# Node front: the first normalisation's scale and constant row by two instructions per chunk

### What is the reference?

```python
def _L0_gnn_ref(x, edge_index, edge_weight, W1, b1, W2, b2):
    ...
    out = (1.0 + EPS) * x + agg
    h = jax.nn.relu(out @ W1 + b1)
    return h @ W2 + b2
...
x = _layernorm(x + _L0_gnn_ref(x, edge_index, edge_weight, L0_gnn_W1, L0_gnn_b1, L0_gnn_W2, L0_gnn_b2), axis=-1)
x = _layernorm(x + _L1_gnn_ref(x, edge_attr_128, edge_index, ...), axis=-1)
```

### What was edited?

The four instructions over one row group each (multiply by the group's scale, add the constant row) give way to one multiplication over the whole chunk, by the scales broadcast along the features, in place in `va`, and one addition of the constant row broadcast over the groups, into `vv`. A new semaphore `spreaded` orders the two; they are neighbours in VectorE's order.

```diff
-                def mix(c, j, s):
+                def stretch(c, j, s):
 
                     n, b = parts_of(c), s % 2
                     v.wait_ge(inverted, c + 1)
-                    for g in range(G):
-                        last = v.scalar_tensor_tensor(
-                            out=vv[0:n, s, g, :], in0=va[0:n, b, g, :], scalar=sd[0:n, b, g:g + 1],
-                            in1=env.h0[0:n, :], op0=ALU.mult, op1=ALU.add)
-                    last.then_inc(mixed, 1)
+                    v.tensor_tensor(va[0:n, b, :, :], va[0:n, b, :, :],
+                                    sd[0:n, b, :].rearrange("p (g a) -> p g a", a=1).broadcast_to([n, G, F]),
+                                    ALU.mult).then_inc(spreaded, 1)
+
+                def mix(c, j, s):
+                    n, b = parts_of(c), s % 2
+                    v.wait_ge(spreaded, c + 1)
+                    v.tensor_tensor(vv[0:n, s, :, :], va[0:n, b, :, :], spread(env.h0[0:n, :]), ALU.add)\
+                        .then_inc(mixed, 1)
...
-                pipeline(Steps(v, own), DC, NS, (3, invert), (4, invert2), (2, add), (3, mix), (4, mask), (2, sample),
+                pipeline(Steps(v, own), DC, NS, (3, invert), (4, invert2), (2, add), (3, stretch), (3, mix), (4, mask), (2, sample),
                          (3, sample2), (4, offset), (2, measure), (3, measure2))
```

More of the change, by code:

```diff
@@ L1612, in dense_front @@
         (filled, stored, masked, with_bias, turned, copied, hidden, relued, projected, added, measured,
-         rooted, measured2, rooted2, scaled, normed, grammed, one_col, own,
+         rooted, measured2, rooted2, scaled, normed, grammed, one_col, own, spreaded,
          sampled, inverted, mixed, sampled2, inverted2, zeroed, cols_in, keyed, keys_out, keys_in, bounded,
@@ L1616, in dense_front @@
             "filled* stored* masked with_bias turned copied hidden relued projected added measured rooted "
-            "measured2 rooted2 scaled normed grammed one_col own sampled inverted mixed sampled2 "
+            "measured2 rooted2 scaled normed grammed one_col own spreaded sampled inverted mixed sampled2 "
             "inverted2 zeroed cols_in keyed keys_out keys_in* bounded* bounds_out* rest_in rest_got rest_out")
@@ L1729, in invert @@
                     v.reciprocal(sd[0:n, b, :], sd[0:n, b, :]).then_inc(inverted, 1)
+                def stretch(c, j, s):
+                    n, b = parts_of(c), s % 2
+                    v.wait_ge(inverted, c + 1)
+                    v.tensor_tensor(va[0:n, b, :, :], va[0:n, b, :, :],
+                                    sd[0:n, b, :].rearrange("p (g a) -> p g a", a=1).broadcast_to([n, G, F]),
+                                    ALU.mult).then_inc(spreaded, 1)
                 def mix(c, j, s):
                     n, b = parts_of(c), s % 2
-                    v.wait_ge(inverted, c + 1)
-                    for g in range(G):
-                        last = v.scalar_tensor_tensor(
-                            out=vv[0:n, s, g, :], in0=va[0:n, b, g, :], scalar=sd[0:n, b, g:g + 1],
-                            in1=env.h0[0:n, :], op0=ALU.mult, op1=ALU.add)
-                    last.then_inc(mixed, 1)
+                    v.wait_ge(spreaded, c + 1)
+                    v.tensor_tensor(vv[0:n, s, :, :], va[0:n, b, :, :], spread(env.h0[0:n, :]), ALU.add)\
+                        .then_inc(mixed, 1)
                 def sample2(c, j, s):
```

### Where does the old version spend its time?

How to read it: one execution, slowest core, us unless ns; L and a number is a source line. 1 busy time by engine, 2 the same in 40 slices (tenths; PEclk the granted TensorE clock), 3 DMA queues, 4 the chain that set the end, 5 groups by cost and what they waited for, 6 DMA issues and landing times. The chain is left out here.

```text
span 5646.9 us, 71486 instructions
## 1 busy us (share of the span) xinstructions
PE 3773.7 (67%) x12675; PEld 2123.1 (38%) x12675; DVE 3284.2 (58%) x10412; ACT 2590.1 (46%) x4748; POOL 1827.3 (32%) x1826
## 2 busy tenths in 40 slices
PE   5614656664653334444366899897999898998763
PEld 1200235553432332333243455443444443444652
DVE  6914979996663444755423444477455585434874
ACT  0300335553344445733344444454555564565884
POOL 0051035553665771077642000043000241000437
PEclk8955989997786665666688999999999998998555
DMA  1232233333343334433364655487766686545873
GB/s 35 72 85 36 70 72 94 92 91 77 97 108 90 106 105 112 124 82 83 74 182 147 213 183 184 167 276 205 217 203 204 228 266 172 159 153 162 273 243 110
DMA packets 747455, 797.45 MB, mean 141 GB/s; under 512 B 217757, under 2 KB 446508, under 8 KB 747226
## 3 DMA queue, kind: packets, MB, share of 16 engines
q1 hardware_dynamic: 694012, 703.48, 41.4%
q0 software_dynamic: 53312, 92.60, 6.7%
HBM read 486.94 MB, written 312.74 MB: 142 GB/s over the span
## 5 line engine op out<-in xcount | busy, mean ns | idle before, releaser
L866 POOL DMA_INDIRECT gs_hs<-scratch_hr,gs_ix x208 | 222.1, 1068 | 1423.2 <-DMA gs_ix<-scratch_index 1375.4
L2452 PE MATMUL pbn_p<-pbn_y,l_w 128*128 128x512 f32 x1176 | 550.9, 591 | 0.0
L2483 DVE COPY pbn_z<-pbn_p 128x512 f32<-128x512 f32 (+1 forms) x294 | 202.8, 690 | 595.5 <-PE pbn_p L2452 595.3
L2403 ACT ACTIVATE pbn_y<-pbn_p,norm 128x512 f32<-128x512 f32 (+1 forms) x588 | 423.1, 769 | 183.5 <-PE pbn_p L2443 183.5
L2103 PE MATMUL gs_p<-gs_h,l_w1e 128*128 128x512 f32 (+1 forms) x784 | 363.0, 606 | 54.7 <-ACT gs_h L2115 29.8
L2443 PE MATMUL pbn_p<-pbn_h,l_w1e 128*128 128x512 f32 (+1 forms) x784 | 370.6, 596 | 19.1 <-ACT pbn_h L2388 19.1
L2589 POOL TENSOR_TENSOR rn_x<-rn_x,bias_rows 128x512 f32<-128x512 f32 x98 | 124.3, 1268 | 647.5 <-DMA rn_x<-scratch_x 647.4
L2452 PEld LDWEIGHTS pbn_p<-pbn_y,l_w 128*128 128x128 f32 x1176 | 223.1, 190 | 279.0 <-issue 270.7
L2145 DVE BATCH_NORM_STATS2 node_stats<-gs_p 128x512 f32 (+1 forms) x392 | 247.4, 682 | 107.1 <-PE gs_p L2103 107.1
L880 PE MATMUL df_pg<-df_x 128*128 128x129 f32 (+1 forms) x784 | 139.1, 331 | 193.4 <-ACT df_x L1817 193.4
L888 PE MATMUL rn_po<-wts,rn_h 128*128 128x128 f32 (+1 forms) x784 | 202.0, 439 | 93.3 <-ACT rn_h L2600 92.3
(11 more groups left out here) (486 smaller groups left out, 9762.4 us busy)
## 6 DMA issues: line engine op xcount, KB each, us to landing
scratch_zb<-pbn_z SPq DMA_DIRECT2D x194, 256.0 KB
scratch_hr<-pbn_r SPq DMA_DIRECT2D x194, 256.0 KB, 2.3
scratch_x<-e_xo SPq DMA_DIRECT2D x104, 256.0 KB, 2.9
df_x<-in_x SPq DMA_DIRECT2D x97, 256.0 KB
scratch_x<-df_x SPq DMA_DIRECT2D x97, 256.0 KB
pbn_x<-scratch_x SPq DMA_DIRECT2D x97, 256.0 KB
gs_zn<-scratch_zb SPq DMA_DIRECT2D x97, 256.0 KB, 5.9
pbn_z<-scratch_zb SPq DMA_DIRECT2D x97, 256.0 KB
```

The costliest lines, as they stand in the source:

```text
L866: pool.indirect_dma_start(out=out[:, g, :], out_offset=None, in_=table, in_offset=bass.IndirectOffsetOnAxis(ap=ix[:, g * NIX + k:g * NIX + ...
L2403: act.activation(y[:, s, k, 0:n], p1[s % 2][k][:, 0:n], ACT.Relu, scale=norm1[:, 0, k:k + 1], bias=norm1[:, 1, k:k + 1]).then_inc(own_a, o ...
L2452: last = pe.matmul(p2[s % 2][:, 0:n], env.w2[:, i, k, :], y[:, s, k, 0:n], start=k == 0, stop=k == 1)
L2483: v.tensor_copy(z2[:, s, 0:n], p2[s % 2][:, 0:n]).then_inc(written, 1)
```

### What were the times without the change?

| what | value |
|---|---|
| time, median of 3 runs | 5642.67 us (5641.8 to 5648.95) |
| the profiled execution, its own time | 5648.45 us |
| its span | 5646.9 us |
| VectorE busy over the span | 3284.2 us (58%) |
| first and last start of the four instructions of `mix` | 797.0 and 1358.3 us |
| stretch 1000 to 1150 us: VectorE busy | 135.60 us |
| same stretch: TensorE, ScalarE, GpSimd busy | 98.48, 79.97, 82.37 us |
| same stretch: granted TensorE clock | 0.92 |

### What was predicted before the run?

VectorE was taken to bound the node front: 0.69 + 1.0 + 0.69 = 2.39 us (as written) against 2.21 us, 0.18 us more a chunk, 17 us over 97 chunks. Forecast 5660 us, range 5628 to 5674 us.

### Faster or slower?

| | before | changed |
|---|---|---|
| time, median (8 runs each) | 5643.69 us (5636.18 to 5649.67) | 5659.99 us (5651.28 to 5662.15) |
| span of the profiled execution | 5646.9 us | 5658.5 us |
| first to last start of the second statistics (`sample2`) | 800.5 to 1359.3: 558.8 us | 799.9 to 1373.4: 573.5 us |
| the same over 97 steps from chunk to chunk | 5.76 us | 5.91 us |

What follows compares the result with a forecast made beforehand.

Steps and rivals of the forecast that it cites:

- VectorE sets the pace: Node front, 97 chunks of 5.8 us: VectorE idles only 0.55 us a chunk, so its work moves the end.
- About 1.0 us of the 2.21 us is a wait for what VectorE and GpSimd share: The four removed VectorE instructions hold it 2.21 us a chunk; unhindered by GpSimd's bias addition they take about 1.2 us.
- Unhindered, two are more work than four, by 0.2 to 0.3 us: Two added 128x512 VectorE instructions, about 0.69 us each, take 1.38 to 1.48 us a chunk without GpSimd in the way.
- GpSimd takes its turn at the gap between the two and holds up the second: GpSimd's bias addition starts 0.17 us into the multiplication, gets its turn after it and delays VectorE's addition by 1.0 us.
- The hold-up hides the dependence: VectorE's wait of about 0.1 us for the multiplication's result disappears beneath the 1.0 us wait for GpSimd.
- The size of the hold-up: VectorE's wait for GpSimd's bias addition, taken as the same 1.0 us a chunk with four instructions and with two.
- The rival, that the multiplication by four scales per partition doesn't exclude GpSimd,: GpSimd runs beneath the multiplication, leaving 0.65 us of wait: 2.03 us, 0.18 less a chunk, 5626 us; chance of faster 0.22.

### Why was the prediction right?

It forecast 5660 us, 17 us slower, and 5659.99 us was measured, 16.3 us slower. That the two agree to the hundredth is luck: the changed kernel's own runs spread over 11 us, and the stage gave 14.7 us. The mechanism isn't luck. The main cause, shown: VectorE sets the pace of the node front, and the two whole-chunk instructions keep it 0.15 us longer per chunk than the four, 2.36 us against 2.21 us; over 97 chunks that is 14.6 us, and the stage grew by 14.7 us. Step by step:

- **VectorE sets the pace.** It idles 0.55 us a chunk in both kernels, and what was added to it came out at the end of the stage. When 1.08 us a chunk were taken off it in the 92 chunks that had them, by letting GpSimd's bias addition start after the four instructions, the stage lost 98.4 us and the kernel 89.8 us (5640.24 to 5550.46 us).
- **About 1.0 us of the 2.21 us is a wait for what VectorE and GpSimd share.** Shown by that same run: the four instructions then take 1.13 us (the prediction said about 1.2; each overlaps the next by 0.08 us and not by 0.06) and leave 1.08 us of wait. The Trainium skill, page "SBUF — State Buffer", section "Who interferes with whom", says that a VectorE instruction with two SBUF inputs contends with a GpSimd instruction that reads SBUF, and that one with at most one SBUF input doesn't, outside VectorE's modes that use two ports for one tensor. The traces agree: the multiplying and adding instructions wait, and the statistics with their one input take 0.86 us for four with GpSimd's addition beneath them as without.
- **Unhindered, two are more work than four, by 0.2 to 0.3 us.** With GpSimd's addition moved out of the way in both forms, the pair takes 1.41 us and the four 1.13 us: 0.28 us. Of that 0.12 us is the dependence of the second on the first (it starts 0.72 us after it, an independent instruction 0.60 us after it). VectorE stands idle for only 0.04 us of this, where the prediction took about 0.1 us; the rest is the overlap of 0.08 us that the pair loses. The other 0.16 us is work: four 128x128 instructions that multiply and add in one pass against two passes over 512 elements. An estimate from the same runs: an independent instruction follows after 0.26 us at 128 elements and after 0.60 us at 512, so about 0.15 us goes with each instruction and 0.09 us with each hundred elements. Two instructions fewer save 0.30 us, and 512 elements more cost 0.45 us.
- **GpSimd takes its turn at the gap between the two and holds up the second.** The multiplication keeps its 0.68 us, the addition takes 1.64 us. GpSimd's addition ends 1.13 us after the multiplication does, as it ended 1.12 us after the first of the four in the kernel before. With a 128x4 product put between the two that product took 1.23 us and the addition 0.68 us.
- **The hold-up hides the dependence.** Without the hold-up the pair costs 26.8 us of the stage more than the four, with it 14.7 us. The small product between the two wins 5.9 us of the stage without the hold-up and 0.2 us with it. This is shown by one profiled execution of each kernel and not by the medians, whose differences here are within the spread of the runs.
- **The size of the hold-up was taken as the same 1.0 us in both; it isn't quite.** It is 2.21 - 1.13 = 1.08 us with four and 2.36 - 1.41 = 0.95 us with two, so the chunk grew by 0.28 - 0.13 = 0.15 us and not by the 0.18 us forecast. With the small product put between the two it is 1.23 - 0.15 = 1.08 us again, so the 0.13 us that is missing with two is the dependence's share of the same wait. The forecast's own sum, 0.69 + 1.0 + 0.69, is 2.38 and not 2.39 us; 2.36 us was measured.
- **The rival, that the multiplication by four scales per partition doesn't exclude GpSimd,** asked for 2.03 us per chunk and got 2.36 us. GpSimd's addition, 1.27 us where nothing hindered it, took 1.65 us once it started 0.16 us into the multiplication: it waited there. The time given for this rival, 5626 us, lay outside the range given, 5628 to 5674 us.

The 1.6 us between 14.7 us in the stage and 16.3 us between the medians is smaller than the spread of the runs and stays unexplained.

### What carries over to other kernels?

Fewer instructions are not less time: count the passes over the elements against the cost that goes with each instruction, from rows of both sizes, before you split a fused multiply-add to get wider instructions. Where one instruction of a uniform group is four times as long as its neighbours (1359 ns beside 339), look at what the other engine is doing at that moment; the wait falls on whichever two-operand instruction comes next, so the remedy is in the start of the other engine's work: letting GpSimd's addition wait for the four instructions (`mixed`) instead of the addition before them (`added`) took 1.6% off the whole kernel. And a wait can hide another: filling the gap of the dependence won 0.2 us of the stage while the hold-up stood above it, and 5.9 us without it.

### What did the runs show that was not expected?

GpSimd's preparation of an indirect DMA, which follows its addition, is held up as well. On GpSimd from 850 to 1300 us, before and then after (duration ns min/median/max):

```profile
L1682 POOL DMA_INDIRECT df_bounds<-scratch_bounds,df_key x154: 940/955/967, 852.2 to 1295.9; - x154
```

```profile
L1682 POOL DMA_INDIRECT df_bounds<-scratch_bounds,df_key x150: 940/1094/1249, 853.1 to 1296.1; - x150
```

There are two per chunk. In the changed kernel the one that starts at 1008.19, while the big addition is running until 1008.59, takes 1.24 us, and all 90 that begin beneath such an addition take 1.23 to 1.25 us; in the kernel before, with 128x128 instructions running at that moment, none in this window took over 0.967 us. Why the shorter instructions don't hold it up is not shown. The Trainium skill, "SBUF — State Buffer", section "Who interferes with whom", tells of a probe in which a `tensor_tensor` did not stall a DMA issued by GpSimd, and infers as the reason that it takes only the read side of the shared ports, while generating descriptors needs the write side. The 1.24 us of this gather, whose indices lie in SBUF, differs from that probe, though no run separated the reading of the indices from the writing of descriptors. It cost nothing, as GpSimd still waited 1.67 us a chunk for VectorE.

TensorE's clock rose when the stage got shorter. Windows of 1000 to 1150 us, in the kernel before and then in the one with the four instructions and GpSimd's addition started after them (us, busy time by engine with counts, granted clock, DMA share, GB/s):

```profile
1000.00:1150.00 150.00, 98.48 (x576) 78.25 (x575) 135.60 (x644) 79.97 (x208) 82.37 (x77) 0.92 0.36 91
```

```profile
1000.00:1150.00 150.00, 105.43 (x696) 81.72 (x697) 132.81 (x788) 97.34 (x253) 99.97 (x95) 1.00 0.43 111
```

The granted clock is 1.00 in the second, the 2.4 GHz level throughout, with TensorE busy for 105.43 us of 150; before it is 0.92 on average, with 98.48 us. The higher clock isn't what shortened the stage: in the same window the changed kernel was granted 0.93 and the one with the small product between the two 0.86, and their stages took 573.5 and 573.3 us.
